# Softmax denominators from ones over both key halves on TensorE, fewer waits on TensorE, and contiguous scratch copies

## The edit

The denominators' matmul takes pT itself, both key halves, in place of `pairs`; Pool's sums and their semaphore go. On TensorE many waits are dropped in the steady loop and stand only in the first and last batches (`edge`), some are moved, and the gate's logits move from the end of sub-step 3 to after the scores of the next sub-step 0. DVE's order of two groups in a sub-step is changed. The second-layer input x2 goes to a scratch array in DRAM laid out by partition (4 KB runs at the store, 8 KB at the load) in place of the output array, and the picked scores likewise.

```diff
-    def load_x(self, sp, out, slot, done):
-        sp.dma_start(self.xr[:, 2 * slot:2 * slot + 2, :, :].rearrange("p b t n -> p (b t) n"),
-                     out[2 * slot:2 * slot + 2].rearrange("b (t p) n -> p (b t) n", p=P)).then_inc(done, 16)
+    def load_x(self, sp, x2_dram, slot, done):
+        sp.dma_start(self.xr[:, 2 * slot:2 * slot + 2, :, :], x2_dram[slot]).then_inc(done, 16)
...
-                    sp.dma_start(out[b - 1].rearrange("(t p) n -> p t n", p=P),
+                    sp.dma_start(x2_dram[2 * g + (k - 1) // 2, :, (k - 1) % 2, :, :],
                                  xr[:, (k - 1) % 2, :, :]).then_inc(x2_out, 16)
...
-                    if attn:
-                        for a in range(EX):
-                            after(pool, expd, EX * (HB * b + s) + a + 1)
-                            after(pool, pv, HB * b + s)
-                            nc.gpsimd.tensor_tensor(pairs[:, 2 * a:2 * a + 2, :], pT[:, 2 * a:2 * a + 2, 0, :],
-                                                    pT[:, 2 * a:2 * a + 2, 1, :], ALU.add).then_inc(paired, 1)
...
-                            after(act, paired, EX * (HB * b + s - 1) + a + 1)
...
+                    if s in (1, 3) and prep:
+                        low_half_qk(b + 1, s - 1, A[1])
                     if s == 1 and ahead:
                         low_half_T(b + 2, 0, cT[:, k % 2], cT_hi, cT_lo)
-                    if s in (1, 3) and prep:
-                        low_half_qk(b + 1, s - 1, A[1])
-                    if s == 2 and ahead:
-                        low_half_T(b + 2, 0, xT[:, k % 2], xT_hi, xT_lo)
...
                     if s == 2 and fin:
                         add_residual(b - 1, (k - 1) % 2, 1)
+                    if s == 2 and ahead:
+                        low_half_T(b + 2, 0, xT[:, k % 2], xT_hi, xT_lo)
+                    if s == 2 and fin:
...
             def project_qk(n, c, bank, par):
-                after(pe, xT_lo, 2 * (n + 1))
-                after(pe, cT_lo, 2 * (n + 1))
...
             def project_v(n, t, par):
-                after(pe, cT_lo, 2 * (n + 1))
...
             def project_o(n, t):
+                if t == 0:
+                    after(pe, o_lo, HB * n + HB)
                 for kk in range(KC):
-                    after(pe, o_lo, HB * n + kk + 1)
...
             def weigh(n, s, par):
-                after(pe, expd, EX * (n + 1))
-                after(pe, o_norm, n)
                 for kt in range(TT):
                     for c in range(HB):
                         mm(O[32 * c:32 * c + 32, 0:T], v[:, par, kt, DK * (HB * s + c):DK * (HB * s + c) + DK],
                            pT[:, c, kt, :], start=(kt == 0), stop=(kt == TT - 1), skip_group_check=True)
-                for c in range(HB):
-                    after(pe, paired, EX * n + c // 2 + 1)
-                    last = mm(O[32 * c:32 * c + 32, T:2 * T], ones_wide[:, 0:DK], pairs[:, c, :], start=True, stop=True,
-                              skip_group_check=True)
+                for kt in range(TT):
+                    for c in range(HB):
+                        last = mm(O[32 * c:32 * c + 32, T:2 * T], ones_wide[:, 0:DK], pT[:, c, kt, :], start=(kt == 0),
+                                  stop=(kt == TT - 1), skip_group_check=True)
...
+                edge = isinstance(b, int) and (b < 2 or b >= B - 2)
...
                     if attn:
-                        after(pe, qk_lo, n + 1)
+                        if edge:
+                            after(pe, qk_lo, n + 1)
                         after(pe, expd, EX * n)
                         scores(n, s)
+                    if s == 0 and late:
+                        if edge:
+                            after(pe, x2T_out, 2 * (b - 1))
+                        for c in range(KC):
+                            last = mm(M[E * c:E * c + E, 0:T], gwT[:, c, :], x2T[:, c, :], start=True, stop=True,
+                                      skip_group_check=True)
+                        last.then_inc(part_mm, 1)
...
                     if attn if s >= 1 else fin:
-                        after(pe, v_out, 2 * (bb + 1))
+                        if edge:
+                            after(pe, v_out, 2 * (bb + 1))
+                            after(pe, expd, EX * (HB * bb + ss + 1))
+                            after(pe, o_norm, HB * bb + ss)
                         weigh(HB * bb + ss, ss, (k if s >= 1 else k - 1) % 2)
...
-    picked_dram = nc.dram_tensor("picked_scratch", [NG, P, T], F32, kind="Internal").ap()
+    picked_dram = nc.dram_tensor("picked_scratch", [P, NG, T], F32, kind="Internal").ap()
+    x2_dram = nc.dram_tensor("x2_scratch", [B // 2, P, 2, TT, D], F32, kind="Internal").ap()
```

More of the change, by code:

```diff
@@ L119, in __init__, with attention_and_routing @@
         self.g_in = sem("g_in_f")
-    def load_x(self, sp, out, slot, done):
-        sp.dma_start(self.xr[:, 2 * slot:2 * slot + 2, :, :].rearrange("p b t n -> p (b t) n"),
-                     out[2 * slot:2 * slot + 2].rearrange("b (t p) n -> p (b t) n", p=P)).then_inc(done, 16)
-def attention_and_routing(nc, sh, w1, w2, x, ctx, g_xattn, wq, bq, wk, bk, wv, bv, wo, bo, gate_w, gate_b, out,
+    def load_x(self, sp, x2_dram, slot, done):
+        sp.dma_start(self.xr[:, 2 * slot:2 * slot + 2, :, :], x2_dram[slot]).then_inc(done, 16)
+def attention_and_routing(nc, sh, w1, w2, x, ctx, g_xattn, wq, bq, wk, bk, wv, bv, wo, bo, gate_w, gate_b, x2_dram,
                           merged_dram, picked_dram):
@@ L147, in attention_and_routing @@
         pT = sh.over("pT", biases_at + 2 * TT * D, [P, HB, TT, T])
-        pairs = sh.over("pairs", biases_at + 2 * TT * D + HB * TT * T, [P, HB, T])
         xr = sb("xr", [P, 2, TT, D])
@@ L296, in attention_and_routing @@
             sem(n) for n in ("score", "maxed", "max_hi", "max_lo", "max_mm", "max_out"))
-        turned, expd, paired, pv = (sem(n) for n in ("turned", "expd", "paired", "pv"))
+        turned, expd, pv = (sem(n) for n in ("turned", "expd", "pv"))
         den_ln, den_guess, den_close, den_inv, o_norm, o_hi, o_lo = (
@@ L383, in step @@
                         after_apart(pool, r_dve, N_RDVE * g, passed_pool)
-                        pool.dma_start(picked_dram[g - 1], picked[:]).then_inc(p_out, 16)
+                        pool.dma_start(picked_dram[:, g - 1, :], picked[:]).then_inc(p_out, 16)
                 if isinstance(b, int) and b == B - 2:
@@ L732, in step @@
                 routing = routes(b, k)
-                last_use = isinstance(b, int) and b >= B - 1
+                edge = isinstance(b, int) and (b < 2 or b >= B - 2)
                 q = (k - 2) % GB
@@ L746, in step @@
                             after(pe, r_tout, g)
-                        elif late:
-                            after(pe, lg_out, b - 1)
-                        else:
+                        elif edge:
+                            if late:
+                                after(pe, lg_out, b - 1)
                             after(pe, xT_lo, 2 * (b + 2))
@@ L753, in step @@
                         after(pe, n1_out, 2 * (b + 3))
-                        after(pe, cT_lo, 2 * (b + 3))
                         if routing:
                             after(pe, r_mout, g)
+                        if edge:
+                            after(pe, cT_lo, 2 * (b + 3))
                         turn_tiles(xt, 0, xT_mm)
@@ L759, in step @@
                         after(pe, n2_out, 2 * b)
[L760 to L763, removed]
+                        if edge:
+                            after(pe, xT_lo, 2 * (b + 3) if ahead else 2 * B)
+                        if not ahead:
                             after(pe, lg_out, b - 1)
@@ L769, in step @@
                     if s == 0 and attn:
-                        after(pe, v_out, 2 * b + 1)
+                        if edge:
+                            after(pe, v_out, 2 * b + 1)
+                            after(pe, cT_lo, 2 * (b + 1))
                         project_v(b, 1, k % 2)
                     if s == 1 and fin:
-                        if attn:
+                        if edge and attn:
                             after(pe, v_out, 2 * (b + 1))
-                        else:
+                        elif edge:
                             after(pe, x2_sum, 2 * (b - 1))
@@ L778, in step @@
                     if s == 2 and prep:
-                        if fin:
+                        if edge and fin:
                             after(pe, x2_sum, 2 * (b - 1) + 1)
-                        else:
+                        elif edge:
                             after(pe, v_out, 2 * (b + 1))
+                        if edge:
+                            after(pe, xT_lo, 2 * (b + 2))
                         project_qk(b + 1, 1, A[0], (k + 1) % 2)
                     if s == 3 and prep:
-                        after(pe, qk_lo, HB * (b + 1) + 2)
+                        if edge or not fin:
+                            after(pe, qk_lo, HB * (b + 1) + 2)
```

(39 more changed lines are left out.)

## What the kernel has to compute

```python
def attn(q, k, v):                        # x, ctx: (32, 256, 512) f32
    qh = split_heads(q @ Wq + bq); kh = split_heads(k @ Wk + bk); vh = split_heads(v @ Wv + bv)
    a = softmax(einsum('bhqd,bhkd->bhqk', qh, kh) / sqrt(32))
    return merge_heads(einsum('bhqk,bhkd->bhqd', a, vh)) @ Wo + bo
x = x + tanh(g_xattn[0]) * attn(layernorm(x), ctx, ctx)
def ffn(x):
    probs = softmax(einsum('bsd,ed->bse', x, gate_w) + gate_b, axis=-2)
    vals, idx = top_k(probs per expert over the 256 tokens, 8)
    merged = einsum('bked,bke->bed', x[idx], vals)
    h = gelu(concat(merged, 1) @ w1[e]); o = concat(h, 1) @ w2[e]
    return zeros_like(x).at[idx].add(o * vals)
x = x + tanh(g_ffn[0]) * ffn(layernorm(x))
```

## Baseline

| | us |
|---|---|
| median of 3 runs | 2275.24 |
| the profiled execution, its own time | 2274.66 |
| its span in the profile | 2273.0 |
| TensorE (PE) busy | 1915.5 |
| DVE busy | 1116.4 |
| ACT busy | 804.4 |
| Pool busy | 530.4, of which the sums into `pairs` 329.4 |

### One profiled run, no edit

The page is one execution under the profiler, slowest core; times in us unless marked ns, Lnnn a source line. Parts: engine busy times, 40 slices in busy tenths (PEclk is TensorE's granted clock), DMA queues, the critical chain, the costliest instruction groups (busy, mean ns, idle before and its releaser), DMA issues. The chain is left out here.

```text
span 2273.0 us, 47738 instructions
## 1 busy us (share of the span) xinstructions
PE 1915.5 (84%) x19070; PEld 1265.5 (56%) x19070; DVE 1116.4 (49%) x2125; ACT 804.4 (35%) x1601; POOL 530.4 (23%) x519
## 2 busy tenths in 40 slices
PE   5999999999999999999999999976766666666665
PEld 3777777777777777777777777752211111211132
DVE  4577667766677676766766667641100000000034
ACT  3455555545445555545545554441000000000000
POOL 0234323433333333332333333330000000000000
PEclk7999999999999999999999999987978788787765
DMA  4111111111112111211111111157999999999999
GB/s 133 36 48 57 48 46 48 57 50 43 41 47 74 40 39 55 66 40 45 48 40 61 50 39 39 45 228 271 422 422 423 422 422 422 423 422 422 422 352 394
DMA packets 96214, 386.42 MB, mean 170 GB/s; under 512 B 9101, under 2 KB 10125, under 8 KB 63086
## 3 DMA queue, kind: packets, MB, share of 16 engines
q1 hardware_dynamic: 84614, 359.96, 40.8%
q10 hardware_dynamic: 8704, 16.78, 1.9%
q0 software_dynamic: 2688, 6.82, 0.8%
HBM read 344.99 MB, written 38.40 MB: 169 GB/s over the span
## 5 line engine op out<-in xcount | busy, mean ns | idle before, releaser
L566 DVE TENSOR_REDUCE rawmax<-S 128x8 f32<-128x2048 f32 x128 | 293.1, 2290 | 228.5 <-PE S L698 228.5
L375 POOL TENSOR_TENSOR pairs<-pT 128x512 f32<-128x512 f32 x256 | 329.4, 1308 | 63.4 <-ACT pT L508 63.4
L369 POOL TENSOR_TENSOR oT<-o_n,oT 128x256 fp32r<-128x256 f32 x128 | 95.4, 746 | 958.6 <-ACT oT L402 958.6
L1022 PE MATMUL OP<-ring,hT 128*32 128x512 f32 x1024 | 179.3, 864 | 158.5 <-DMA ring<-L_ffn_w_in 155.3
L508 ACT ACTIVATE pT<-S 128x1024 f32<-128x1024 f32 x256 | 248.4, 1022 | 39.7 <-PE S L713 38.4
L673 PE MATMUL A<-xT,w_q 128*128 128x256 f32 x1536 | 220.2, 294 | 1.4 <-DVE xT L545 1.4
L673 PE MATMUL A<-cT,w_k 128*128 128x256 f32 x1536 | 206.5, 284 | 0.0
L689 PE MATMUL A<-w_o,oT 128*128 128x512 f32 x768 | 202.1, 413 | 1.3 <-POOL oT L369 1.3
L673 PEld LDWEIGHTS A<-xT,w_q 128*128 128x128 f32 x1536 | 194.6, 193 | 14.7 <-DVE xT L545 1.8
L673 PEld LDWEIGHTS A<-cT,w_k 128*128 128x128 f32 x1536 | 195.4, 194 | 0.0
L1022 PEld LDWEIGHTS OP<-ring,hT 128*32 128x32 f32 x1024 | 44.8, 152 | 269.0 <-issue 264.9
(11 more groups left out here) (136 smaller groups left out, 2700.7 us busy)
## 6 DMA issues: line engine op xcount, KB each, us to landing
ring<-L_ffn_w_in SPq DMA_DIRECT2D x256, 1024.0 KB, 26.3
xt<-x_in SPq DMA_DIRECT2D x32, 512.0 KB, 4.2
ct<-ctx_in SPq DMA_DIRECT2D x32, 512.0 KB, 3.6
xr<-x_in SPq DMA_DIRECT2D x32, 512.0 KB, 3.5
y_out<-xr SPq DMA_DIRECT2D x32, 512.0 KB, 5.0
xr<-y_out SPq DMA_DIRECT2D x16, 1024.0 KB, 23.3
y_out<-xr ACTq DMA_DIRECT2D x32, 512.0 KB, 15.8
outs_scratch<-o POOLq DMA_DIRECT2D x30, 64.0 KB, 5.0
```

The costliest lines, as they stand in the source:

```text
L369: nc.gpsimd.tensor_tensor(oT[:, 1, ss, :], o_n[:, ss % 2, :], oT[:, 0, ss, :], ALU.subtract).then_inc(o_lo, 1)
L375: nc.gpsimd.tensor_tensor(pairs[:, 2 * a:2 * a + 2, :], pT[:, 2 * a:2 * a + 2, 0, :], pT[:, 2 * a:2 * a + 2, 1, :], ALU.add).then_inc(pair ...
L566: nc.vector.reduce_max(rawmax[:], S[:].rearrange("p c (q t) -> p c q t", q=TT), axis=AX.X, negate=True).then_inc(maxed, 1)
L1022: last = mm(OP[n][B * c:B * c + B, :], hT[:, n, s, B * c:B * c + B], ring[:, PER * n + KC + c, D * s:D * s + D], start=(s == 0), stop=(s = ...
```

## Forecast, written ahead of the run

The prediction took TensorE's own time plus its idling waits to bound the attention stage. It summed 2275 + 45 - 12 - 10 - 8 = 2290 us, shaded to 2286 us, range 2260 to 2302.

## Measured

The kernel now needs 1.8% more time.

The changed kernel takes 2318.91 us (median of 4 runs, 2316.28 to 2321.07) against 2275.18 us before (4 runs, 2272.94 to 2281.95): a ratio of 1.0185, 95% interval 1.0164 to 1.0207, some 43 us slower. The profiled execution took 2316.28 us, its span is 2314.4 us.

A forecast was written before the change was run, and what follows sets the result against it.

The forecast's parts named there:

- TensorE sets the pace of the attention stage: Attention stage: TensorE's groups follow almost without a gap, so its own time plus the waits that idle it count.
- The denominators come to cost 0.89 us, +45 us: Softmax denominators on TensorE: 16 passes like the values, 0.89 us instead of 0.54 us in 128 head groups, +45 us.
- Pool's sums are off TensorE's path: Attention stage: Pool's sums were said not to count towards the path that TensorE sets; no size of their own.
- the wait for the row maxima gives back 12 us: TensorE's 30.3 us idle in 38 pieces: longer TensorE steps and reordered DVE work were to take back 12 us.
- The waits for the routing copy stay: TensorE's waits for the routing copy, 15.3 us, were to remain as they are.
- The dropped waits give 10 us: TensorE's dropped waits, nearly all already satisfied: 0.3 us of handling per batch in 32 batches, -10 us, a loose estimate.
- The last stage gives 8 us: Last 93 us: half the gap from 373 to 422 GB/s closes, 6 us; with quicker issue and picked scores, -8 us.
- The way to the other side: Each dropped wait costs TensorE time recorded as busy, about 1.2 us per batch: 38 us instead of 10, ending at 2262 us.
- 4 us more off the sum: Forecast shaded from the sum of 2290 us to 2286 us, because the dropped waits' allowance can hardly be below nothing.

## Afterwards

### Why the prediction failed

I forecast 2286 us, 2260 to 2302: slower, with three quarters of TensorE's added work balanced by what the rest gives back. The kernel takes 2318.91 us, 43 us more than before.

The main cause: ones over both key halves double TensorE's passes for the softmax denominators, on the engine that sets the pace. A group of four heads takes 0.98 us instead of 0.54 us from start to start, 0.44 us in 128 groups or 56 us. About 31 us of it come back, since Pool's sums no longer delay DVE's row maxima; with the denominators alone changed the kernel takes 2301.77 us, a ratio of 1.0109, +25 us. The other parts add some 20 us: with the denominators as before and all else changed it takes 2300.14 us, a ratio of 1.0091.

Point by point:

- **TensorE sets the pace of the attention stage, so its added time counts in full.** Right, nearly in full. With the denominators alone changed, three of the four sub-steps of a batch grow by 0.37 to 0.42 us of the 0.44 us.
- **The denominators come to cost 0.89 us, +45 us.** Too small: they come to 0.98 us from start to start. I took the time of the values' group, which is followed by a group of the same shape; the denominators' group is followed by one of another shape, which is the likely reason and was not tested by itself. The term is 56 us; it would have been seen from the 0.54 us of the 8 passes, which is already 0.1 us over half of 0.89 us.
- **Pool's sums are off TensorE's path, and the wait for the row maxima gives back 12 us, through longer TensorE steps and DVE's new order.** The wait was the right one, mechanism and size were wrong: it gave back about 31 us, and Pool's sums were on the path by way of DVE. The longer step comes behind the wait and gives DVE nothing ahead of it. DVE's order did little: with Pool's sums back in use and DVE's order kept as changed, TensorE idles for 27.3 us in 33 pieces ahead of the maxima, for 30.3 us in 38 before. The cause is that a Pool operation holds up DVE: two DVE operations on 8 columns take 0.17 us alone and up to 1.2 us when a Pool operation of 1.3 us runs, and each ends as the Pool operation ends. With the sums run again and used by nobody, TensorE's and DVE's work the same, their means go from 248 and 175 ns to 439 and 438 ns, and the kernel from 2318.91 to 2353.87 us. The row was in reach: 0.77 us of idle in one sub-step of each batch, beside a DVE operation of 1.19 us that takes 0.17 us elsewhere.
- **The waits for the routing copy stay.** Right: 15.3 us in 7 pieces before, 15.4 us in 7 after.
- **The dropped waits give 10 us, and can hardly give less than nothing.** This is the step that failed most; the 10 us rested on no row, and no run shows them. With all of these waits put back into the changed kernel it takes 2296.42 us, 22 us less, while TensorE executes 588 instructions more. They were free where they stood. Dropping them cost in two ways. Awaiting all four low halves of the attention output at once delays the output projection by 0.15 us in most batches and by 0.6 us in five, some 7 us in all. And the loop of the shorter program lies where a second idle time of 1.1 to 1.5 us follows each of its four turns, and the v projection behind it takes 4.3 to 5.1 us instead of 3.0 us in three of four turns: 10.4 us in all. With 150 waits added ahead of the loop all four second idle times are gone and the first stage's scores take 8.6 us less from first to last; the kernel then takes 2320.18 us, no less, since its first scores start 8.3 us later.
- **The last stage gives 8 us.** It gave 0.7 us. Loads of 8 KB runs are issued in 2.1 us instead of 4.9 us, but the stage moves 33.6 MB, and its last 93 us run at 376 GB/s after and 373 GB/s before, with the DMA engines busy throughout (share 0.99 and 1.02); a load that is issued earlier lands 36.1 us after its issue instead of 23.3 us. So quicker issue alone gave nothing.
- **The way to the other side, each dropped wait costing hidden time**, did not happen: with the waits put back a batch takes 44.95 us, without them 45.11 us.

With the measured terms: 2275 + 56 - 31 + 19 - 1 = 2318 us, where 1 us is the last stage's, 31 us is the difference that Pool's unused sums make in the sub-steps (0.97 us in 32 batches) and 19 us that of the dropped waits between the two traces. The errors partly cancel: the maxima's wait gave back 19 us more than I allowed, the denominators, the dropped waits and the last stage came out 47 us worse, and I had taken 4 us more off the sum.

On the exclusion of Pool and DVE, the Trainium skill, page "SBUF — State Buffer", section "Who interferes with whom", says that a DVE instruction with two inputs in SBUF contends with a GpSimd instruction that reads SBUF, and that the contention for the shared port pair is an exclusive lock. The traces agree: both mx operations have two inputs in SBUF, and in the sub-step read above each ends within 0.04 us of the end of a Pool operation, while the reduction that reads PSUM keeps its 2290 ns before and after.

On the loop's turn, the Trainium skill, page "Runtime: NRT & Kernel Launch", section "Instruction fetch mechanics", says that instructions come in blocks of 16 KiB (256 of them), and that a taken branch outside the loaded window stalls. The trace agrees on the size (2.42 MB in 148 transfers on one instruction queue are 16.4 KB each) and on a stall at each turn, 1.3 to 1.7 us. The same section calls the cost of crossing a block mostly hidden. That the second gap is a block's edge is inferred: it has a fixed place in the program (it came 16 instructions earlier when 16 more stood ahead of the loop, and went away with 75 more), and all 16 such gaps, in four kernels, end 1.2 to 1.5 us after a transfer on that queue has landed; no row names the releaser. If it is one, crossing it 62 instructions behind a turn was not hidden but cost 1.1 to 1.5 us, and there the measurement decides.

### What to carry to other kernels

On the engine that sets the pace, satisfied waits among matmuls cost nothing here, and matmul passes cost nearly their whole time: take work off before waits. Before moving work from Pool to a busy engine, look for short DVE operations that now and then take as long as a Pool operation; that delay, not Pool's busy time, is what the move gives back. Moving Pool's work to another moment might give it back as well, which was not tried here. After any edit of an engine's program that has a loop, look at the idle time at the loop's turn in the new trace, and compare steady batches apart from turns.

### What the runs showed of the hardware that was not expected

- Two DVE operations of 8 columns took up to 1.20 and 1.23 us beside Pool operations of 1.3 us, 0.17 us alone. DVE's reduction, which reads PSUM, took 2290 ns with and without Pool's sums.
- At each of the four turns of TensorE's loop it idled for 1.3 to 2.5 us, and in some layouts of the program a second time, 1.1 to 2.3 us, 23 or 31 matmuls later.
- Behind an idle time of about 2 us a projection of 12 matmuls took either 3.0 us or 4.1 to 5.5 us, in the same kernel now one, now the other (in the kernel before, sub-step 1 with routing took 14.8 us three times and 16.2 to 16.4 us four times). The granted clock goes with it: 0.68 on average over a v projection behind the two gaps in the changed kernel, so part of it at the lower level of 1.2 GHz, and 1.00, 2.4 GHz, behind the one gap in the kernel with all waits back. In the windows (length, busy us of PE, PEld, DVE, ACT, Pool, PEclk, DMA share, GB/s), of the changed kernel and then of the other:

```profile
1003.60:1007.70 4.10, 4.10 (x13) 3.05 (x12) 1.16 (x5) 0.38 (x1) 0.00 (x0) 0.68 0.02 4
```

```profile
991.70:994.50 2.80, 2.80 (x12) 2.10 (x12) 2.73 (x5) 0.38 (x1) 0.00 (x0) 1.00 0.00 0
```

- 150 waits in a row, 75 instructions, ahead of the first batch and on a value that its first matmul waits for anyway, delayed its first scores by 8.3 us, about 0.11 us for each instruction, while 588 waits spread among matmuls cost nothing that can be seen.
